# Attention and routed feed-forward layer on eight cores: quad 3 by halves of the tokens, quad 2's sums added by VectorE, tiles 0 to 3 prepared during half B

**Trace summary.** The page is one execution under the profiler, slowest core; times in us unless marked ns, Lnnn a source line. Parts: engine busy times, 40 slices in busy tenths (PEclk is TensorE's granted clock), DMA queues, the critical chain, the costliest instruction groups (busy, mean ns, idle before and its releaser), DMA issues.

```text
span 234.7 us, 3572 instructions; the slowest of 8 cores (231.8 to 234.7 us)
## 1 busy us (share of the span) xinstructions
PE 195.6 (83%) x1163; PEld 98.6 (42%) x1166; DVE 162.5 (69%) x459; ACT 125.3 (53%) x280; POOL 75.4 (32%) x119
## 2 busy tenths in 40 slices
PE   7667998887898999999999998994079899998930
PEld 6214753332332433334333332220058777776720
DVE  3045889787877869788697880173884577677984
ACT  1141421635677777786777888994077662414211
POOL 1041560516534122145221453158345211102142
PEclk9897999999999999999999999998556999999995
DMA  5843392402723923100031001320100000001011
GB/s 89 210 110 99 87 264 80 118 16 68 203 73 98 313 114 48 52 4 0 5 50 51 0 3 30 59 58 15 31 0 1 3 0 0 22 3 46 0 67 45
DMA packets 14604, 14.88 MB, mean 63 GB/s; under 512 B 4903, under 2 KB 12423, under 8 KB 14327
## 3 DMA queue, kind: packets, MB, share of 16 engines
q1 hardware_dynamic: 13217, 12.74, 20.5%
q0 software_dynamic: 736, 1.41, 2.5%
q10 hardware_dynamic: 633, 0.50, 1.1%
HBM read 5.80 MB, written 1.15 MB: 30 GB/s over the span
## 4 chain that ended last, share of the span: by engine, by line
PE 51%; DVE 22%; ACT 10%; DMA 5%; issue 4%; SPq 3%; POOL 3%; ACTq 0%; POOLq 0%; DVEq 0%
PE ps_o L835 13%; DVE shown L657 12%; PE ps_m L802 8%; PE ps_s L856 8%; PE ps_h L1378 7%; ACT probs L623 5%; PE ps_y L1418 4%; DMA x_t<-x_t_d 3%; PE ps_o L751 3%; SPq L353 2%; PE ps_t L1418 2%; PE ps_k L1403 1%; PE ps_c L1387 1%; PE ps_m L856 1%; DVE hm L1258 1%
## 5 line engine op out<-in xcount | busy, mean ns | idle before, releaser
L657 DVE CUSTOM_DVE_ANT_0 shown<-ps_m,causal 128x640 bf16<-128x640 f32 (+3 forms) x96 | 80.8, 886 | 18.7 <-PE ps_m L802 18.3
L623 ACT ACTIVATE probs<-ps_s 128x512 f32<-128x512 f32 (+3 forms) x171 | 77.1, 511 | 28.7 <-PE ps_s L856 27.4
L802 PE MATMUL ps_m<-ks,qs 96*128 96x512 bf16 (+3 forms) x192 | 46.3, 328 | 7.8 <-DVE mx L657 5.1
L856 PE MATMUL ps_s<-qs,ks 99*128 99x512 bf16 (+3 forms) x171 | 47.3, 331 | 0.9 <-ACT probs L623 0.7
L549 POOL TENSOR_SCALAR_AFFINE_SELECT probs<-probs 128x512 f32<-128x512 f32 x32 | 20.3, 635 | 75.6 <-ACT probs L623 75.5
L835 PE MATMUL ps_o<-probs,vq 128*32 128x512 f32 (+3 forms) x384 | 40.7, 497 | 2.7 <-ACT probs L623 1.2
L856 PEld LDWEIGHTS ps_s<-qs,ks 99*128 99x128 bf16 x171 | 15.1, 97 | 40.3 <-ACT probs L623 28.7
L802 PEld LDWEIGHTS ps_m<-ks,qs 96*128 96x128 bf16 x192 | 16.5, 98 | 25.6 <-DVE mx L657 14.2
L1378 PE MATMUL ps_h<-xm,ffn_weights 128*128 128x256 f32 (+1 forms) x100 | 23.9, 382 | 0.9 <-DVE xm L1218 0.9
L1378 PEld LDWEIGHTS ps_h<-xm,ffn_weights 128*128 128x128 f32 x100 | 17.9, 219 | 3.4 <-DVE xm L1218 1.3
L1123 ACT ACTIVATE hid<-ps_h,ffn_weights 128x256 f32<-128x256 f32 (+1 forms) x20 | 8.6, 430 | 14.2 <-PE ps_h L1378 14.1
(11 more groups left out here) (115 smaller groups left out, 249.1 us busy)
## 6 DMA issues: line engine op xcount, KB each, us to landing
ffn_weights<-ffn_d SPq DMA_DIRECT2D x1, 1555.0 KB, 11.5
qs<-parts SPq DMA_DIRECT2D x12, 128.0 KB, 2.4
ks<-parts SPq DMA_DIRECT2D x12, 128.0 KB, 2.4
x_t<-x_t_d SPq DMA_DIRECT2D x4, 256.0 KB, 8.0
x_rows<-x_rows_d SPq DMA_DIRECT2D x1, 1024.0 KB, 7.3
qs<-parts SPq DMA_DIRECT2D x14, 64.0 KB, 2.7
ks<-parts SPq DMA_DIRECT2D x14, 64.0 KB, 2.0
heads_in<-o_sb SPq DMA_DIRECT2D x12, 64.0 KB, 2.5
```

Of the source, the lines that this page charges most:

```text
L623: act.activation(probs[:, (NST * j + st) % PB, h, 0:width], score_bank(n)[:, 0:width], ACT.Exp, scale=SCALE)\
L657: taken = dve.tensor_tensor_reduce(out=shown[:, k % 2, i * CHUNK:i * CHUNK + width], in0=unit[:, i * CHUNK:i * CHUNK + width], in1=causal[ ...
L802: return pe.matmul(out, qs[0:TROWS, c, j * QUAD + h, q], ks[0:TROWS, kc, j * QUAD + h, 0:wide], start=start, stop=stop)
L856: pe.matmul(score_bank(n)[:, 0:width], ks[0:MROWS, kt // CT, j * QUAD + h, kt % CT * P:(kt % CT + 1) * P], qs[0:MROWS, c, j * QUAD + h, of ...
```

**Old kernel.**

| | before |
|---|---|
| time, median of 3 runs | 238.59 us |
| profiled execution's own time | 236.47 us |
| its span on the slowest core | 234.7 us |
| TensorE matmul busy | 195.6 us (83%), 1163 instructions |
| VectorE busy | 162.5 us (69%), 459 instructions |
| ScalarE busy | 125.3 us (53%), 280 instructions |
| GpSimd busy | 75.4 us (32%), 119 instructions |

**Task.**

```python
def _L0_attn_ref(x, W_qkv, W_out):            # x: (8, 1024, 256), 16 heads of 16
    qkv = einsum('bsd,ndh->bnsh', x, W_qkv)
    q, k, v = split(qkv, 3, axis=-1)
    attn = einsum('bnqh,bnkh->bnqk', q, k) * (1 / sqrt(16))
    attn = softmax(attn + causal_mask, axis=-1)
    out = einsum('bnqk,bnkh->bnqh', attn, v)
    out = out.reshape(B, -1, S)               # memory order: no transpose back
    return einsum('bds,nhd->bsd', out, W_out) # W_out enters as its sum over n and h

def _L0_ffn_ref(x, ...):                      # 9 paths of width 64
    m = mix_kernel[0]*x[s-1] + mix_kernel[1]*x[s] + mix_kernel[2]*x[s+1]
    h = einsum('bsd,pdm->bspm', m, W1) + b1
    paths = einsum('bspm,pmd->bspd', h, W2) + b2
    scores = tanh(m @ Wo1 + bo1) @ Wo2 + bo2
    chosen = paths[argmax(scores)]            # one path for each token
    return layernorm(x + chosen, gamma, beta)

x = layernorm(x + _L0_attn_ref(x, ...))
x = layernorm(x + _L0_ffn_ref(x, ...))
```

**Change tried.** Quad 3 alone takes its queries in another order. Half A holds the 64-wide first parts of the 128-query blocks, half B the second parts; half A fills token tiles 0 to 3 and half B tiles 4 to 7, all 16 columns of each head. A half has eight steps (key tiles 0, 7, 1, 6, 2, 5, 3, 4) of widths 512, 448 down to 64; narrow steps put two or four heads in one bank and one exponential, so that a half has 22 exponentials where a chunk pair had 48 in all. Every step of quad 3 is masked, by one operation over 128 columns. All scores of quad 3 wait for both chunks' maxima, so the row pass runs ahead faster (RISE). Quad 2's sums go by four DMAs straight into place, and VectorE inverts, weighs and adds them. All eight value transfers of quad 3 are issued by GpSimd, all eight of sums by SyncE. During half B, VectorE adds and normalises tiles 0 to 3, copies their transposes and mixes chunks 0 and 1; the transposes stand before the last two value steps on TensorE; half B's scores use three banks. The feed-forward buffers now share memory with attention's, and the FFN's orders on VectorE, ScalarE and TensorE change accordingly.

```diff
+LATE = 2
+HALVED = 3
+HW = P // 4
-STEPS = [(0, 0), (0, 3), (0, 1), (0, 2), (1, 1), (1, 0), (1, 5), (1, 4), (1, 7), (1, 3), (1, 6), (1, 2)]
+CHUNK_STEPS = [[0, 3, 1, 2], [1, 0, 5, 4, 7, 3, 6, 2]]
+HALF_STEPS = [0, 7, 1, 6, 2, 5, 3, 4]
+BLOCKS = [(j, c) for j in range(QUADS) for c in range(CHUNKS)]
+def step_width(j, c, kt):
+    if j >= HALVED:
+        return CHUNK - kt * 2 * HW
+    return CHUNK - max(kt * P - c * CHUNK, 0)
+for _s, (_j, _c, _kt) in enumerate(STEPS):
+    _m = min(QUAD, CHUNK // step_width(_j, _c, _kt)) if _j >= HALVED else 1
+    _m = 2 if _m == 3 else _m
+    ENTRIES += [(_s, tuple(range(h, h + _m))) for h in range(0, QUAD, _m)]
-TURN_SCORES = 7
+TURN_SCORES = 4
+RISE = 1.08
+NARROW_FROM = first_entry(QUADS - 1, CHUNKS - 1)
+TURNED_BEFORE = {NSTEPS - 2: 0, NSTEPS - 1: 1}
...
@@ attention, GpSimd
+                elif j >= HALVED:
+                    pool.wait_ge(exps, ENTRIES_TO[s])
+                    tile = probs[:, s % PB, :, 0:2 * HW].rearrange("p n (i j) -> p n i j", i=2)
+                    pool.affine_select(out=tile, in_=tile, compare_op=ALU.is_ge, fill=0.0, base=c * HW,
+                                       pattern=[[0, QUAD], [2 * HW, 2], [1, HW]], channel_multiplier=-1).then_inc(masked, 1)
+                if 0 < j <= LATE and st in (8, 10, 11):
+                    add_quad(j - 1, (8, 10, 11).index(st))
+                if (j, st) == (QUADS - 1, 5):
+                    early(pool, "prepare")
+                if (j, st) == (QUADS - 1, 9):
+                    send_last(0)
+                if (j, st) == (QUADS - 1, 13):
+                    early(pool, "norms")
+            send_last(1)
...
@@ attention, VectorE
+            def third_weights():
...
+                        dve.wait_ge(third_sums_sent[h], 16)
+                        dve.reciprocal(sums_in[:, n, :, :], sums_in[:, n, :, :]).then_inc(third_inverted, 1)
...
+            def add_third():
...
+                dve.wait_ge(o_sent[LATE], 16 * QUAD)
+                dve.tensor_tensor(heads, heads, sums_in[:, cols, :, :], ALU.mult).then_inc(third_weighed, 1)
+                dve.tensor_tensor(rows, rows, heads, ALU.add).then_inc(third_weighed, 1)
...
+            third_weights()
             keep_o(QUADS - 1, 0)
+            add_third()
...
@@ attention, TensorE: scores of quad 3, and the end
+                if n == (first_entry(j, 1) if j < HALVED else first_entry(j)):
                     pe.wait_ge(maxima_sent[j][1], 16)
...
-            while s < QUADS * NST:
+            while s < NSTEPS:
+                if s in TURNED_BEFORE:
+                    early(pe, TURNED_BEFORE[s])
                 values(s)
                 s += 1
...
@@ feed forward, VectorE
+        def early_vector(dve):
...
+            dve.wait_ge(added, LATE)
+            begin_stats(0)
             last_weights(0)
+            add_last(0)
             first_norm(0)
             first_norm(1)
             normalize(0)
             normalize(1)
+            keep_transposed(0)
+            start_mix(0)
             mix(0)
+            keep_transposed(1)
+            start_mix(1)
             mix(1)
+            begin_stats(1)
+        def vector(dve):
             choose(0)
             mask_hidden(0)
             choose(1)
+            last_weights(1)
+            add_last(1)
+            first_norm(2)
+            first_norm(3)
+            mask_hidden(1)
+            mix(2)
+            second_norm(0)
             mix(3)
             mix(4)
+            choose(2)
+            last_norm(0)
...
@@ feed forward, TensorE
+            for c in range(2):
+                for i in range(2):
+                    hidden(c, i)
+                if c == 0:
+                    pe.wait_ge(exps, NENT)
+                route(c)
+                for i in range(2, MC):
+                    if c and i - 2 < len(mask_banks(0)):
+                        masks(0, i - 2)
+                    hidden(c, i)
+            pe.wait_ge(o_kept, CHUNKS * QUADS)
+            output(0, range(FCH[0][1]))
+            masks(1, 0)
+            masks(1, 1)
             transposes(2)
+            masks(1, 2)
+            output(1, (0,))
+            transposes(3)
+            output(1, (1,))
```

More of the change, by code:

```diff
@@ L152, in rows_before_scores @@
     per_quad = sum(costs) / QUADS
-    widths = [step_shape(st)[1] + 60 for st in range(NST) for _ in range(QUAD)]
+    widths = [step_width(*STEPS[s]) * len(heads) + 60 for s, heads in ENTRIES]
+    quad_width = [sum(w for w, (s, _) in zip(widths, ENTRIES) if STEPS[s][0] == j) for j in range(QUADS)]
     before, done, i, last = [], 0.0, INTRO_ROWS, 0
     spent = sum(costs[:i])
-    for n in range(QUADS * NSC):
+    for n in range(NENT):
         mine = []
-        while i < len(ROWS) and (i < FIRST_ROWS + n if n <= QUAD * CT else spent / per_quad <= done + LEAD) \
+        while i < len(ROWS) and (i < FIRST_ROWS + n if n <= QUAD * CT else spent / per_quad <= RISE * done + LEAD) \
                 and (i < len(ROWS) - 1 or n >= last + TURN_SCORES):
@@ L164, in rows_before_scores @@
         before.append(mine)
-        done += widths[n % NSC] / sum(widths)
+        done += widths[n] / quad_width[STEPS[ENTRIES[n][0]][0]]
     assert i == len(ROWS)
@@ L173, with score_banks, last_user @@
 WIDE = BANKS + 4
-PV_AT = [end + (PV_LAG if end < WIDE_FROM + WIDE else WIDE_LAG) for end in range(QUAD, QUADS * NSC + 1, QUAD)]
+NARROW_FROM = first_entry(QUADS - 1, CHUNKS - 1)
+def score_banks():
+    banks = []
+    for n in range(NENT):
+        if n < WIDE_FROM:
+            banks.append(n % BANKS)
+        elif n < NARROW_FROM:
+            banks.append((n - WIDE_FROM) % WIDE)
+        else:
+            banks.append((n - NARROW_FROM) % BANKS)
+    return banks
+SCORE_BANKS = score_banks()
+def last_user(n):
+    return max((m for m in range(n) if SCORE_BANKS[m] == SCORE_BANKS[n]), default=-1)
+PV_AT = [end + (PV_LAG if end < WIDE_FROM + WIDE or last_step(QUADS - 1, 0) - 2 < s <= last_step(QUADS - 1, 0) else WIDE_LAG)
+         for s, end in enumerate(ENTRIES_TO)]
+TURNED_BEFORE = {NSTEPS - 2: 0, NSTEPS - 1: 1}
+assert all(a < b for a, b in zip(PV_AT, PV_AT[1:]))
 def taken_by_vector(k):
@@ L473, in sync, with gpsimd @@
                 send_max(sp, j, 1)
-                if j:
-                    sp.wait_ge(o_kept, CHUNKS * j)
-                    send_sums(j - 1)
+                sp.wait_ge(o_kept, CHUNKS * j)
+                if j > LATE:
+                    send_third_sums()
                     send_out(j - 1)
[L478 to L485, removed]
-                for h in range(QUAD):
[L487 to L493, removed]
+                    continue
+                send_sums(j - 1)
+                send_out(j - 1)
+                load_sums(j - 1)
+                send_max(sp, j + 1, 0)
+                spread_inverse(j - 1)
+            for half in range(2):
+                sp.wait_ge(o_kept, CHUNKS * (QUADS - 1) + half + 1)
+                for h in range(QUAD):
+                    send_last_sums(sp, half, h)
+        def gpsimd(pool, early):
             pool.memset(causal[:, 0:SEQ - P], 0.0).then_inc(zeros_made, 1)
@@ L538, in add_quad, with send_last @@
                     pool.tensor_tensor(rows, rows, heads, ALU.add).then_inc(added, 1)
+            def send_last(half):
+                pool.wait_ge(o_kept, CHUNKS * (QUADS - 1) + half + 1)
+                for h in range(QUAD):
+                    send_last_values(pool, half, h)
             split_late(EARLY)
[L541 to L557, removed]
+            for s, (j, c, kt) in enumerate(STEPS):
+                st = s - first_step(j, 0)
+                if j == 0 and st in (3, 5, 7):
+                    split_late(EARLY + (3, 5, 7).index(st) + 1)
+                if j < HALVED and kt >= c * CT:
+                    pool.wait_ge(exps, ENTRIES_TO[s])
+                    tile = probs[:, s % PB, :, 0:P]
+                    pool.affine_select(out=tile, in_=tile, compare_op=ALU.is_ge, fill=0.0, base=0,
+                                       pattern=[[0, QUAD], [1, P]], channel_multiplier=-1).then_inc(masked, 1)
+                elif j >= HALVED:
+                    pool.wait_ge(exps, ENTRIES_TO[s])
+                    tile = probs[:, s % PB, :, 0:2 * HW].rearrange("p n (i j) -> p n i j", i=2)
[9 more added lines that the diff above has]
+                    early(pool, "norms")
@@ L607, in scalar @@
             act.activation(wsum[:, :], ps_o[:, 0:D], ACT.Copy).then_inc(wsum_kept, 1)
[L608 to L614, removed]
+            keep_at = {PV_AT[last_step(j, c)]: (j, c) for j, c in BLOCKS[:-2]}
+            for n, (s, heads) in enumerate(ENTRIES):
+                width = step_width(*STEPS[s])
                 for k in ROWS_BEFORE[n]:
@@ L717, in vector, with tensor @@
                     row(i)
-            for n in range(QUADS * NSC):
+            for n in range(NENT):
                 for k in ROWS_BEFORE[n]:
                     row(k)
-                j, left = divmod(n, NSC)
```

(100 more changed lines are left out.)

351 lines of the change are left out of this document (192 added, 159 removed).

**Effect.** New time over old: 1.020, so slower.

| | before | after |
|---|---|---|
| time, median | 238.04 us (5 runs) | 243.44 us (5 runs) |
| profiled execution's own time | 236.47 us | 243.44 us |
| its span on the slowest core | 234.7 us (core 2) | 241.7 us (core 7) |
| TensorE busy | 195.6 us, 1163 instructions | 199.7 us, 1226 instructions |
| VectorE busy | 162.5 us | 172.9 us |

The kernel after takes 1.020 times as long (95% interval 1.0158 to 1.0242): 4.8 us more. In some executions a group of cores shows a lower granted clock and takes some per cent longer; this ratio and all that follow are formed without them.

A forecast was written before the change was run, and what follows sets the result against it. Quad 3 was taken as bound by TensorE, ScalarE close behind. 8 us gained at the hand-over, plus 3 from the clock, minus 3 for added costs, gave 230.5 us from 238.59; range 225.5 to 236 us, eight times in ten.

The forecast's parts named there:

- The chain of half A takes the same 12.2 us, and 3 us for transfers by GpSimd and copies by VectorE: Attention to feed-forward hand-over: half A's 12.2 us chain ends near 162.5 us; 3 us added for GpSimd's transfers and VectorE's copies.
- Half A's sums are kept near 150 us, so the first hidden product comes at 165.5 us, 8 us earlier: Hand-over: tiles 0 to 3 need half A only, so the first hidden product moves from 173.72 to about 165.5 us.
- Sixteen steps, three banks, the maxima one block sooner and a second wait cost 3 us together: Quad 3 and tiles 4 to 7: 16 steps not 12, three banks not seven, earlier maxima, second shorter wait; about 3 us lost.
- The last value products and the early transposes hold each other up by 1 to 2 us: End of quad 3: the last value products and early transposes, being in TensorE's order, are held up 1 to 2 us.
- Half B's chain is covered by the products of chunks 0 and 1: Behind the first hidden product: half B's 12 us chain from about 163.5 us is hidden by chunks 0 and 1's products and outputs.
- The clock stays up and gives 3 us: Behind the hand-over: TensorE no longer idles 10 us, so the 10.30 us at clock 0.69 give back up to 3 us.
- The rival named beforehand: Half B and before tiles 4 to 7: late GpSimd masks idle TensorE, clock falls twice, 241 us; slower by over 1%: 0.06.

**Why the prediction was wrong.**

The prediction was 230.5 us, 8 us faster; measured was 243.44 us, 4.8 us slower by the ratio. Two of its steps failed most: that the first hidden product would come 8 us earlier, with about 3 us for everything that attention pays for it, and that the work of tiles 0 to 3 would cover half B's chain. **The main cause: the change did remove the hand-over, in which TensorE waited between attention and the feed-forward part (12.18 us shrank to 0.52 us), and gave back more than that: 8.2 us behind the first hidden product, where tiles 4 to 7 queue on VectorE, and 7.1 to 8.8 us in attention: 4.9 to 6.5 us up to quad 2's first copy out of ps_o, because the row pass must run ahead faster (0.9 us of it ahead of quad 0's first copy), and 2.4 us in quad 3.** These sums by stage come to 3.7 to 5.3 us slower, and the measured 4.8 us lies between.

- *The chain of half A takes the same 12.2 us, and 3 us for transfers by GpSimd and copies by VectorE.* The 12.2 us were about right, the 3 us too much: from the start of half A's copy to the first hidden product it took 13.0 us with both of these included.
- *Half A's sums are kept near 150 us, so the first hidden product comes at 165.5 us, 8 us earlier.* This step failed first. Half A was copied at 159.47 us and the first hidden product came at 172.46 us on the slowest core; counted from quad 0's first copy out of ps_o, it came 3.8 to 5.4 us earlier than before. 150 us was when quad 3's first chunk was copied before, and that chunk has 1280 of the quad's 4608 score columns for each head; half A has 2304, the half. Within the quad the copy moved from 7.3 to 9.3 us behind quad 2's last copy. The other part is that quad 2's last copy itself came later, at 150.16 us instead of 142.18 us on the slowest cores.
- *Sixteen steps, three banks, the maxima one block sooner and a second wait cost 3 us together.* This term was undersized. The maxima alone: with nothing but the faster row pass added to the kernel before, it took 3.5 us longer (ratio 1.0148, 1.0093 to 1.0203), and the stage from quad 0's to quad 2's first copy grew from 59.05 to 62.9 us, on half of the cores 64.5 us. The prediction priced no engine for this. The row pass hands each unit from TensorE to VectorE through two buffers: four more units in the stage are 4.2 us more of VectorE, and TensorE waited 3.1 instead of 0.9 us for VectorE's maxima. What is freed in quad 2 brings back little, as TensorE is busy for 17.7 to 18.2 us of it (18.59 us against 18.77 us before). Nor could the row pass be left slower: ending five score entries later, right ahead of quad 3, it made the kernel after 7.6 us slower still, with waits of 2.4 and 2.1 us ahead of quad 3's scores and the granted clock at 0.50, half speed, for 6.8 us behind the first of them.
- *The last value products and the early transposes hold each other up by 1 to 2 us.* About right for the transposes, but the term was left out of the sum. Quad 3 took 2.4 us longer, and TensorE's own work in it grew by 2.2 us: 1.5 us are the transposes (0.67 and 0.84 us), the rest comes with more and narrower products (186 instead of 138 instructions). Against the kernel before with the faster row pass, quad 3 took 3.8 us longer.
- *Half B's chain is covered by the products of chunks 0 and 1.* It failed. Half B was copied out of ps_o at 171.9 us, and VectorE first touched its sums at 182.6 us, behind two mixes, statistics, two routing choices and chunk 0's masking. TensorE stood idle for 2.8 and 3.0 us. Putting half B's addition right behind the first choice, and the first output's sum ahead of the next mix, gave back 3.6 us (ratio 1.005 instead of 1.020), with VectorE at these sums at 178.5 us on the slowest core. I compared TensorE's work with the length of the chain, and not with VectorE's queue, in which the chain stands behind the work for tiles 0 to 3.
- *The clock stays up and gives 3 us.* It failed with the step before, for the most part. The granted clock fell to 0.50 (1.2 of 2.4 GHz) at the end of the first of the two new holes, and an output (ten matmuls in the trace's count) took 4.61 us instead of 2.32 us. It stayed at 0.50 for 6.8 to 10.2 us, where it had been 17.1 us in the kernel before, part of that idle. Filled with idle matmuls, the holes no longer lowered the clock, and the kernel took 2.9 us less (ratio 1.0078). The Trainium skill, page "TensorE: Matmul & The Clock Gate", section "What's actually happening", says that a gate lets through half of the clock's pulses by how busy TensorE has been recently. By that rule, the trace agrees: the granted clock was 1.00 up to a hole of 2.83 us without a matmul and 0.50 for the 10.2 us behind it.
- The rival named beforehand (GpSimd stuck, masks late, TensorE idle in half B and ahead of tiles 4 to 7, 241 us) had the time nearly right, but by luck: of its path only the last part came, the idle time and the fallen clock ahead of tiles 4 to 7, and there VectorE's queue was the cause. In quad 3 no wait of TensorE for GpSimd's masks shows, and its longest wait was 0.4 us.

What stays open: why the stage from quad 0's to quad 2's first copy took 63.6 us even with the slower of the two faster row passes, and how the growth in quad 3 splits between its steps and its three banks; no run took these banks away. Half of the cores lost another 1.6 us up to quad 2's first copy; why those cores and not the others isn't shown. How VectorE's queue and the halved clock share the 8.2 us behind the first hidden product is known only from the two runs apart, 3.6 and 2.9 us; the rest isn't accounted for.

**What to carry to other kernels.**

When work is moved into another stage's shadow, price it in the queue of the engine that does it, not by the length of its chain: what stands ahead of it on that engine comes first. If a new order needs an input sooner, ask which pass must then run ahead, and whether its engine has room in those stages. Two short idle stretches in place of a long one can still cost the clock, here 6.8 to 10.2 us at 0.50 instead of 17.1 us: look at the granted clock behind each of them.

**What the runs showed of the hardware.**

VectorE's smallest operations took up to seven times as long beside GpSimd. The split of the row maxima is four of them (128x16). In the kernel after, its last subtraction takes 174 to 175 ns, but 1.21 us where GpSimd multiplies at the same time. VectorE's timeline in the kernel after with the slower row pass (RISE 1.04), core 0, in which this fell just ahead of quad 3's first score:

```profile
141.33 1.20 DVE L755 SCALAR_TENSOR_TENSOR mrest<-mx,mparts 128x16 f32<-128x16 f32 x1
142.57 0.17 DVE L758 CAST mparts<-mrest 128x16 bf16<-128x16 f32 x1
142.78 1.11 DVE L760 TENSOR_TENSOR mparts<-mrest,mparts 128x16 bf16<-128x16 f32 x1
```

and GpSimd's in the same execution:

```profile
141.24 1.27 POOL L605 TENSOR_TENSOR heads_in<-heads_in,wsum 128x512 f32<-128x512 f32 x1
142.59 1.27 POOL L611 TENSOR_TENSOR x_rows<-x_rows,heads_in 128x512 f32<-128x512 f32 x1
```

Each slow one started just behind GpSimd's and ends as it ends, at 142.5 and 143.9 us. The conversion between them took 0.17 us; it started just ahead of GpSimd's second operation. That it has one input didn't protect it, for 31 us earlier on the same core it started inside one of GpSimd's and took 1.13 us:

```profile
111.02 1.13 DVE L758 CAST mparts<-mrest 128x16 bf16<-128x16 f32 x1
110.83 1.29 POOL L611 TENSOR_TENSOR x_rows<-x_rows,heads_in 128x512 f32<-128x512 f32 x1
```

The Trainium skill, page "SBUF — State Buffer", section "Who interferes with whom", says that a tensor_tensor with both inputs in SBUF contends with GpSimd's reads, and that a cast can contend as well, where it runs in a mode with two ports. By these rules, the trace agrees: the subtraction took 1.11 us and the conversion 1.13 us; in which mode the conversion ran, the trace doesn't show. The kernel before had such cases too (the split's first operation, which has one input, took 1.11 us at 55.84 us on core 0), but its four splits between quad 0's and quad 2's first copy took 175 ns for each operation. The faster row pass moved one of them onto GpSimd's multiplication.

Half of the cores lost another 1.6 us between quad 0's and quad 2's first copy, in the kernel after and in the kernel before with the faster row pass alone. On core 7 of the kernel after TensorE had 1.61, 1.40 and 1.76 us of work in three stretches of 2 us, with one of the slow subtractions ahead of its longest wait, and the granted clock was then 0.50 for 3.4 us:

```profile
112.00:114.00 2.00, 1.61 (x11) 0.27 (x10) 1.97 (x3) 0.61 (x3) 1.92 (x3) 1.00 0.00 0
114.00:116.00 2.00, 1.40 (x8) 0.52 (x8) 2.00 (x5) 1.11 (x3) 0.84 (x1) 1.00 0.00 0
116.00:118.00 2.00, 1.76 (x12) 0.44 (x12) 1.59 (x7) 0.60 (x1) 0.00 (x0) 0.68 0.00 0
118.00:120.00 2.00, 2.00 (x6) 0.76 (x5) 0.79 (x3) 0.96 (x2) 0.00 (x0) 0.50 0.02 6
```

No single gap there was over 0.6 us. Core 1 of the same execution had the same subtraction of 1.22 us and the same three waits (0.59, 0.41 and 0.24 us), and its granted clock stayed at 1.00.
